# Linear attention: state products with stationary queries, selector products for the own results, new state in another bank, queries spread on GpSimd

### What is the reference?

```python
# first block: "cosine" attention
q_prime, k_prime = relu(q), relu(k)
q_cos, q_sin = q_prime * cos_w, q_prime * sin_w      # by position
k_cos, k_sin = k_prime * cos_w, k_prime * sin_w
context = einsum(q_cos, cumsum(k_cos x v)) + einsum(q_sin, cumsum(k_sin x v))
norm = einsum(q_cos, cumsum(k_cos)) + einsum(q_sin, cumsum(k_sin))
output = context / (norm[..., None] + EPS)
# second block
qf = softplus(q) * (g + 1e-06)
kf = softplus(k)
num = einsum('bhtd,bhtde->bhte', qf, cumsum(kf x v))
den = einsum('bhtd,bhtd->bht', qf, cumsum(kf)) + 1e-06
out = num / den[..., None]
```

### What does the change do?

The product of state and queries has the queries stationary and the state moving, so that its result has tokens along the partitions and goes straight to bank 7 (`CONTEXT`). The own results are alone in bank 6; after the copy to `oT` four products with a constant 0/1 selector (`compact`) add them to bank 7, in place of the four transposes. The new state goes to bank 7 too, beside the context, instead of bank 2. The own results and the masks come in two halves. GpSimd makes `Qbd` (queries spread over a block diagonal) and `qcs` in place of VectorE. The order of the parts changes on TensorE, ScalarE and VectorE.

```diff
--- before.py
+++ after.py
@@ -121,6 +121,7 @@
         hold = sb("hold", [P, TPB], scope=early)
         hm9 = sb("hm9", [P, 2 * HEADS, HD + 1], scope=early)
         low = sb("low", [P, EXPERTS, EXPERTS], scope=early)
+        compact = sb("compact", [P, 4 * (HD + 1)], scope=early)
         vaug = sb("vaug", [P, HEADS, VW], scope=early)
         attn = ExitStack()
         ht = sb("ht", [P, P], scope=attn)
@@ -279,7 +280,7 @@
             (ident[:, :], a["ident"]),
             (wq0[:, :], a["qkv_w"]), (bqk0[:, :], a["bqk0"]), (bkv0[:, :], a["bkv0"].broadcast_to([P, 2 * C])),
             (wo0[:, :], a["out_w"]), (cols0[:, :], a["cols0"]), (hmask[:, :], a["hmask"]), (hold[:, :], a["hold"]),
-            (hm9[:, :, :], a["hm9"]),
+            (hm9[:, :, :], a["hm9"]), (compact[:, :], a["compact"]),
             (cmask[:, :, :], a["cmask"]), (ccol[:, :, :], a["ccol"]),
             (crow[:, :, :], a["crow"].unsqueeze(0).broadcast_to([P, 2, L])),
             (mw1[:, :], a["mlp_w1"]), (mw2[:, :, :], a["mlp_w2"]),
@@ -430,6 +431,8 @@
         def la_project_pe(pe, i, n, cosine):
 
             pe.wait_ge(a_ht, n + 2)
+            pe.wait_ge(a_qf, n + 1)
+            pe.wait_ge(a_kf, n + 1)
             wq, wk = (wq0[:, 0:C], wq0[:, C:2 * C]) if cosine else (wl1[:, 0, :], wl1[:, 1, :])
             pe.matmul(PS[:, 0, 0:P], wq, ht[:, :], start=True, stop=True)
             pe.matmul(PS[:, 0, P:2 * P], wk, ht[:, :], start=True, stop=True).then_inc(a_qk, 1)
@@ -448,7 +451,7 @@
             pe.wait_ge(a_kf, n + 2)
             pe.wait_ge(a_qf, n + 2)
             pe.wait_ge(a_bd, n + 2)
-            pe.wait_ge(a_stm, n + 1)
+            pe.wait_ge(a_pm, 2 * n + 1)
             for q in range(4):
                 if q == 1 and older:
                     pe.wait_ge(a_done, n - 2 + 2)
@@ -456,39 +459,47 @@
                 pe.matmul(PS[:, 2 + q, :], kf[r, :], Qbd[r, :, :].rearrange("p h t -> p (h t)"),
                           start=True, stop=True).then_inc(a_s, 1)
 
+        EACH = HEADS * (HD + 1)
+        CONTEXT = PS[:, 7, 0:EACH].rearrange("p (h v) -> p h v", v=HD + 1)
+
         def la_earlier_pe(pe, i, n, kinds):
 
-            pe.wait_ge(a_oc, n + 1)
+            pe.wait_ge(a_ctx, n + 1)
             pe.wait_ge(a_state, n + 1)
             pe.wait_ge(a_qcs, n + 2)
-            for q in range(4):
-                for c in range(kinds):
-                    mm = pe.matmul(PS[:, 6, q * P:(q + 1) * P],
-                                   state[:, c, 4 * q:4 * q + 4, :].rearrange("p h v -> p (h v)"),
-                                   qcs[:, c, :], start=(q == 0 and c == 0), stop=False, skip_group_check=True)
+            for c in range(kinds):
+                mm = pe.matmul(CONTEXT, qcs[:, c, :], state[:, c, :, 0:HD + 1], start=(c == 0), stop=False,
+                               skip_group_check=True)
             mm.then_inc(a_in, 1)
 
-        def la_own_pe(pe, i, n, kinds):
-
-            w = HEADS * (HD + 1)
-            pe.wait_ge(a_v, n + 2)
-            pe.wait_ge(a_pm, 2 * n + 3)
-            for h in range(HEADS):
+        def la_own_pe(pe, i, n, part):
+
+            if part == 0:
+                pe.wait_ge(a_oc, n + 1)
+                pe.wait_ge(a_v, n + 2)
+            pe.wait_ge(a_pm, 2 * n + 2 + part)
+            for h in range(8 * part, 8 * part + 8):
                 r = VW * (h % 4)
                 mm = pe.matmul(PS[r:r + VW, 6, (h // 4) * P:(h // 4 + 1) * P], vaug[:, h, :], Pm[:, h, :],
-                               start=False, stop=(h == HEADS - 1), skip_group_check=True)
-            mm.then_inc(a_o, 1)
+                               start=True, stop=True)
+            if part == 1:
+                mm.then_inc(a_o, 1)
+
+        def la_new_pe(pe, i, n, kinds):
+
             pe.wait_ge(a_ktok, n + 2)
             for c in range(kinds):
-                mm = pe.matmul(PS[:, 2, c * w:(c + 1) * w], ktok[:, c, :], vaug[:, :, 0:HD + 1], start=True, stop=True)
+                mm = pe.matmul(PS[:, 7, (c + 1) * EACH:(c + 2) * EACH], ktok[:, c, :], vaug[:, :, 0:HD + 1], start=False, stop=True,
+                               skip_group_check=True)
             mm.then_inc(a_st, 1)
 
         def la_otok_pe(pe, i, n):
 
             pe.wait_ge(a_oc, n + 2)
-            pe.wait_ge(a_ctx, n + 1)
+            pe.wait_ge(a_stm, n + 2)
             for q in range(4):
-                mm = pe.transpose(PS[:, 7, q * P:(q + 1) * P], oT[:, q, :], ident[:, :])
+                mm = pe.matmul(PS[:, 7, q * 4 * (HD + 1):(q + 1) * 4 * (HD + 1)], oT[:, q, :], compact[:, :],
+                               start=False, stop=(q == 3), skip_group_check=True)
             mm.then_inc(a_ot, 1)
 
         def la_ctx_pe(pe, i, n, newer):
@@ -500,23 +511,29 @@
 
         def la_pe(pe, i, n, A, B_, C_, cosine):
             kinds = 2 if cosine else 1
+            if A:
+                la_project_pe(pe, i, n, cosine)
             if B_:
                 la_scores_pe(pe, i - 1, n - 1, C_)
             if C_:
                 la_otok_pe(pe, i - 2, n - 2)
-            if A:
-                la_project_pe(pe, i, n, cosine)
             if B_:
+                la_own_pe(pe, i - 1, n - 1, 0)
                 la_earlier_pe(pe, i - 1, n - 1, kinds)
+                la_new_pe(pe, i - 1, n - 1, kinds)
+                la_own_pe(pe, i - 1, n - 1, 1)
             if C_:
                 la_ctx_pe(pe, i - 2, n - 2, B_)
-            if B_:
-                la_own_pe(pe, i - 1, n - 1, kinds)
 
         def la_act(act, i, n, A, B_, C_, cosine):
             if A:
                 act.wait_ge(a_kv, n + 1)
                 act.activation(ht[:, :], XSF[:, ds(i * P, P)], ACT.Copy).then_inc(a_ht, 1)
+            if C_:
+                act.wait_ge(a_o, n - 2 + 2)
+                act.wait_ge(a_ot, n - 2 + 1)
+                act.activation(oT[:, :, :].rearrange("p a t -> p (a t)"), PS[:, 6, :], ACT.Copy).then_inc(a_oc, 1)
+            if A:
                 act.wait_ge(a_qk, n + 2)
             if A and cosine:
                 act.wait_ge(a_bd, n + 1)
@@ -540,30 +557,24 @@
                 act.wait_ge(a_ct, n - 2 + 2)
                 dst = XSA if cosine else H
                 act.activation(dst[:, ds((i - 2) * P, P)], PS[:, 3, 0:P], ACT.Copy).then_inc(a_done, 1)
-            if B_:
-                act.wait_ge(a_o, n - 1 + 2)
-                act.wait_ge(a_ot, n - 1 + 1)
-                act.activation(oT[:, :, :].rearrange("p a t -> p (a t)"), PS[:, 6, :], ACT.Copy).then_inc(a_oc, 1)
-
-        def la_mask_dve(dve, i, n, cosine):
+
+        def la_mask_dve(dve, i, n, q, cosine):
             dve.wait_ge(a_o, n + 1)
-            for q in range(2):
-                dve.wait_ge(a_s, 4 * n + 2 * q + 3)
-                dve.tensor_tensor(Pm[:, 8 * q:8 * q + 8, :],
-                                  PS[:, 2 + 2 * q:4 + 2 * q, :].rearrange("p b (h t) -> p (b h) t", t=P),
-                                  cmask[:, 0 if cosine else 1, :].unsqueeze(1).broadcast_to([P, 8, P]),
-                                  ALU.mult).then_inc(a_pm, 1)
+            dve.wait_ge(a_s, 4 * n + 2 * q + 3)
+            dve.tensor_tensor(Pm[:, 8 * q:8 * q + 8, :],
+                              PS[:, 2 + 2 * q:4 + 2 * q, :].rearrange("p b (h t) -> p (b h) t", t=P),
+                              cmask[:, 0 if cosine else 1, :].unsqueeze(1).broadcast_to([P, 8, P]),
+                              ALU.mult).then_inc(a_pm, 1)
 
         def la_norm_dve(dve, i, n):
 
             dve.wait_ge(a_ot, n + 2)
-            o = PS[:, 7, :].rearrange("p (h v) -> p h v", v=VW)
-            dve.tensor_scalar(nrm[:, :], o[:, :, HD], 1e-6, None, ALU.add).then_inc(a_nrm, 1)
+            dve.tensor_scalar(nrm[:, :], CONTEXT[:, :, HD], 1e-6, None, ALU.add).then_inc(a_nrm, 1)
             dve.wait_ge(a_nrm, n + 2)
             dve.reciprocal(rec[:, :], nrm[:, :]).then_inc(a_rec, 1)
             dve.wait_ge(a_rec, n + 2)
             dve.wait_ge(a_ct, n + 1)
-            dve.tensor_tensor(ctxt[:, :].rearrange("p (h d) -> p h d", d=HD), o[:, :, 0:HD],
+            dve.tensor_tensor(ctxt[:, :].rearrange("p (h d) -> p h d", d=HD), CONTEXT[:, :, 0:HD],
                               rec[:, :].unsqueeze(2).broadcast_to([P, HEADS, HD]), ALU.mult).then_inc(a_ctx, 1)
 
         def la_queries_dve(dve, i, n, cosine):
@@ -577,17 +588,19 @@
                 dve.wait_ge(a_qcs, n + 1)
 
                 dve.scalar_tensor_tensor(qf[:, :], H[:, ds(i * P, P)], 1e-6, qsp[:, :], ALU.add, ALU.mult).then_inc(a_qf, 1)
-            dve.wait_ge(a_qf, n + 2)
-            dve.wait_ge(a_s, 4 * n + 1)
-            dve.tensor_tensor(Qbd[:, :, :], qf[:, :].unsqueeze(1).broadcast_to([P, 4, P]),
+
+        def la_queries_pool(pool, i, n, cosine):
+            wait_apart(pool, a_qf, n + 2)
+            wait_apart(pool, a_s, 4 * n + 1)
+            pool.tensor_tensor(Qbd[:, :, :], qf[:, :].unsqueeze(1).broadcast_to([P, 4, P]),
```

(21 more changed lines are left out.)

### What does the profiler show before the change?

How to read it: one execution, slowest core, us unless ns; L and a number is a source line. 1 busy time by engine, 2 the same in 40 slices (tenths; PEclk the granted TensorE clock), 3 DMA queues, 4 the chain that set the end, 5 groups by cost and what they waited for, 6 DMA issues and landing times.

```text
span 4650.0 us, 163259 instructions
## 1 busy us (share of the span) xinstructions
PE 4067.6 (87%) x67192; PEld 2651.4 (57%) x67192; DVE 3138.8 (68%) x3954; ACT 2402.5 (52%) x3366; POOL 1928.1 (41%) x1854
## 2 busy tenths in 40 slices
PE   6886777777999879998799987999879998799997
PEld 4752223544777447774377753677536776367762
DVE  4752334876888458884588855788548886478864
ACT  3223444334666446664466654566445665456654
POOL 0000000005666146662366633666326664166650
PEclk9998889998999899999999998999999999999998
DMA  2000110002233112231132220232202323023220
GB/s 85 0 0 0 55 55 37 0 0 60 72 74 79 37 42 73 72 77 51 31 74 73 73 63 22 71 76 72 73 14 70 76 72 82 5 72 74 73 72 18
DMA packets 142936, 247.25 MB, mean 53 GB/s; under 512 B 35873, under 2 KB 38689, under 8 KB 140641
## 3 DMA queue, kind: packets, MB, share of 16 engines
q1 hardware_dynamic: 142816, 245.41, 20.3%
HBM read 41.72 MB, written 2.23 MB: 9 GB/s over the span
## 4 chain that ended last, share of the span: by engine, by line
PE 74%; DVE 8%; issue 7%; ACT 6%; POOL 2%; SPq 1%; DMA 1%; DVEq 0%; ACTq 0%; POOLq 0%; PEldq 0%
PE PS L933 21%; PE PS L953 14%; PE PS L1018 8%; PE PS L1009 6%; PE PS L994 5%; PE PS L1310 2%; PE PS L456 2%; PE PS L987 2%; PE PS L1300 1%; PE PS L478 1%; PE PS L466 1%; PE PS L1303 1%; ACT gl L1318 1%; PE PS L774 1%; DVE ve L351 1%
## 5 line engine op out<-in xcount | busy, mean ns | idle before, releaser
L933 PE MATMUL PS<-Wqkv,xt 128*128 128x512 f32 x2304 | 1121.0, 610 | 123.9 <-POOL xt L1171 54.4
L1125 DVE TENSOR_TENSOR m<-PS,ropel 128x1024 f32<-128x1024 f32 x768 | 904.4, 1220 | 463.0 <-ACT sqk L1029 277.9
L1178 POOL TENSOR_TENSOR m<-m 128x512 f32<-128x512 f32 x384 | 490.0, 1276 | 714.2 <-DVE m L1125 714.2
L1185 POOL TENSOR_TENSOR m<-m,rqk 128x1024 f32<-128x1024 f32 x384 | 722.5, 1902 | 107.7 <-ACT rqk L1074 107.7
L933 PEld LDWEIGHTS PS<-Wqkv,xt 128*128 128x128 f32 x2304 | 404.5, 196 | 430.3 <-issue 358.1
L953 PEld LDWEIGHTS PS<-ident,m 128*128 128x128 f32 x3072 | 366.4, 143 | 218.9 <-issue 170.8
L1179 POOL TENSOR_TENSOR m<-m 128x512 f32<-128x512 f32 x384 | 488.4, 1272 | 0.0
L1115 DVE TENSOR_REDUCE ss<-sqk 128x16 f32<-128x1024 f32 x384 | 448.4, 1209 | 0.0
L1018 PE MATMUL PS<-OTs,Wo 128*128 128x128 f32 x3072 | 413.2, 289 | 24.1 <-issue 17.4
L953 PE MATMUL PS<-ident,m 128*128 128x128 f32 x3072 | 406.6, 276 | 11.7 <-POOL m L1185 11.7
L1018 PEld LDWEIGHTS PS<-OTs,Wo 128*128 128x128 f32 x3072 | 374.0, 198 | 45.3 <-issue 20.6
(11 more groups left out here) (211 smaller groups left out, 6799.6 us busy)
## 6 DMA issues: line engine op xcount, KB each, us to landing
Vp<-vst SPq DMA_DIRECT2D x1152, 128.0 KB, 2.4
Vp<-vst SPq DMA_DIRECT2D x768, 64.0 KB, 2.0
weight<-spread SPq DMA_DIRECT2D x8, 2048.0 KB, 6.9
Wqkv<-in_Wqkv SPq DMA_DIRECT2D x6, 1536.0 KB, 6.6
Wo<-in_Wo SPq DMA_DIRECT2D x6, 512.0 KB, 6.6
X<-in_xT SPq DMA_DIRECT2D x1, 2048.0 KB, 9.8
out_xT<-X SPq DMA_DIRECT2D x8, 256.0 KB, 2.1
W<-in_W SPq DMA_DIRECT2D x6, 341.0 KB, 3.0
```

The source lines that it names most:

```text
L933: mm = pe.matmul(PS[:, bank + j, :], x, Wqkv[:, c0:c0 + GW], start=True, stop=True)
L1125: ins = dve.tensor_tensor(heads(product[:, k, :], DH), heads(two_banks((BQ, BK)[k]), DH), table, ALU.mult)
L1178: pool.tensor_tensor(r[:, :, 0:mid], r[:, :, 0:mid], w[:, :, mid:DH], ALU.add)
L1185: pool.tensor_tensor(r, r, rqk[:, half, k * HEADS:(k + 1) * HEADS].unsqueeze(2).broadcast_to([P, HEADS, DH]), ALU.mult).then_inc((t_rotq, ...
```

### What were the times without the change?

| | |
|---|---|
| time, median of 3 | 4646.11 us (4645.69 to 4655.11) |
| profiled execution | 4651.85 us, span 4650.0 us, mean granted clock 0.954 |
| TensorE busy over the span | 4067.6 us (87%) |
| VectorE, ScalarE, GpSimd busy | 3138.8 us (68%), 2402.5 us (52%), 1928.1 us (41%) |
| first mask to last mask of the linear attentions | starts at 71.5 us and 1010.9 us, with MLP, experts and preparation between |
| 100 to 300 us (cosine stage), in each 100 us | TensorE 89 us, VectorE 77 us, ScalarE 22 us busy, clock 1.00 |
| 800 to 1000 us (second stage), in each 100 us | TensorE 79 us, VectorE 82 us, ScalarE 39 us busy, clock 1.00 and 0.98 |
| one mask of half of the heads (L552), 128x1024 | 1.22 us |

### Did it help?

The kernel now needs 3.4% more time.

The changed kernel takes 4812.59 us (median of 4, 4798.25 to 4815.82), the kernel before 4650.61 us (median of 4): 1.0341 times as long, 95% interval 1.0313 to 1.0368. That is 162 us more, where 43 had been forecast.

A forecast was written before the change was run, and what follows sets the result against it. The prediction took a new chain through transpose, copies and projection to bound both linear-attention stages: +0.15 and +1.20 us a pass, over 32 passes each 5 + 38 = +43 us, giving 4689 us, range 4660 to 4720.

The forecast's parts named there:

- What bounds each stage before: Linear-attention stages before the change: TensorE limits the 7.60 us cosine pass, a closed chain the second stage's 7.05 us pass.
- The new chain: Both stages, through late context transpose, copies and projection: 7.75 us a cosine pass (+0.15), 8.25 us a second-stage pass (+1.20).
- GpSimd: Both stages: its spreading, about 1.3 us, and its small multiplies have more than 5 us a pass and cost nothing.
- The gain on TensorE: Cosine pass: earlier-state products fall from 1.95 to about 0.6 us; selector products give about 0.25 us back.
- The other side: First mask after two scores, copies overlapping waits: cosine pass about 6.9 us, second stage 7.05, total 4624 us; faster 0.09.

### Why was the prediction wrong: the chain was right, its clock and the code behind it were not?

The main cause of the slowdown lies in the second linear attention, which takes 98.1 of the 161 us between the two profiled executions, and it has two parts: a chain that the new order closes (39.5 us), and the fall of TensorE's granted clock that the waits in this chain bring about (58.6 us). Another 49.5 us is lost in the six layers behind, in code that the change does not touch.

- **What bounds each stage before.** The prediction said that TensorE bounds the cosine pass of 7.60 us, and a closed chain over the masks the second stage's 7.05 us. The chains before bear this out, but for one thing: in the cosine stage TensorE's work is itself part of a closed chain, with 0.85 us a pass in which it waits for the new state on VectorE (26.2 us over the stage). That shorter state products alone bring nothing in the second stage follows from its chain before, in which they do not stand; no run had them alone.
- **The new chain.** It said that the context transpose, put last on TensorE, makes copy out, copy in and the next projection wait for the second half of the own results, and that this gives 7.75 us a cosine pass and 8.25 us a second-stage pass. Measured: 7.86 us in the cosine stage, which grew by 7.0 us (5 forecast). In the second stage, with throw-away products in TensorE's waits, which hold the clock at 1.00 and leave the chain as it is, the passes take 8.26 us and the stage 256.1 us, 39.5 more than before (38 forecast). That the sums come so close is in part luck, for their terms miss in both directions: in this pass the scores took 1.15 us to the first mask (1.45 forecast), norm and queries 1.51 (1.66), the second half of the own results 0.65 (0.5), the two copies with their latency 1.12 (0.82) and the projection 1.11 (1.0). With the transpose moved ahead again the kernel took 4715.6 us for 4812.6, and with the queries behind the second mask 4745.7 us. The chain sets the stage.
- **The step that failed first: every duration was taken at full clock.** The second stage after the change has a mean granted clock of 0.73, where it had 0.98. Of the two levels, 2.4 and 1.2 GHz, it takes turns: the two products of the query projection took 0.46 us in one pass and 0.77 us in the next, the scores 1.95 to 2.1 us where full clock gives 1.15. In such a pass TensorE waits 1.26 us for the second mask and 1.16 us for the copy of the next tile. Filling these two waits with useless work brought the clock to 1.00 and the stage from 314.7 to 256.1 us: 58.6 us, more than the whole forecast, which had no term for the clock. In the cosine stage TensorE waits only for that copy (1.10 us) and a little for the first mask (0.33 us), and the clock stayed at 1.00. The Trainium skill, page "TensorE: Matmul & The Clock Gate", section "Part 1: The HAM clock gate", says that the throttled state is the default and activity releases it, with just two levels; the trace agrees, with 1.00 where the waits were filled and 0.73 where they were not.
- **The second step that failed: nothing outside the changed stages was counted.** The part behind the second stage grew from 3639.1 to 3688.6 us at nearly the same busy times. TensorE stood still 1.0 to 2.7 us at a time in the middle of rows of equal products, in the first passes of a layer and at its end, 76.5 us in all for 54.3 before. The changed kernel has 51 TensorE instructions fewer ahead of the layers (1531 for 1582, counted in the program, each loop body once). With 52 useless ones put in front of the layers the kernel took 4764.7 us and this part 3630.8 us, with the attention stages at 243.6 and 310.9 us, nearly as slow as without them (243.0 and 314.7); with 120 useless ones inside the code of the second stage the part took 3635.9 us. So the place of TensorE's code is the cause. The pauses lie on code transfers: 43 of 47 overlap a 16 KB transfer on the profile's instruction queue, and from 1270.5 to 1640 us there is neither transfer nor pause. The kernel before makes 101 such transfers behind the stage as well; what differs is how long TensorE stands still for them. No row names the engine that a transfer is for, so that they carry TensorE's code is concluded from these times. The page "Runtime: NRT & Kernel Launch" of the Trainium skill, section "Instruction fetch mechanics", says that each engine fetches its code in blocks ahead of execution, and that crossing a block is mostly hidden; the trace shows the blocks of 16 KB, but here pauses of 1.0 to 2.7 us at them are not hidden, and their sum changes with the place of the code, so the measurement decides.
- **GpSimd.** The prediction said that its spreading has room and costs nothing. It took 1.04 us and two small products 0.87 us in a pass of 7.86 us, and it is in none of the chains that were read. In the second stage, from 820 to 1100 us, it waited 243.5 us for VectorE's queries. Right.
- **The gain on TensorE.** Forecast 1.95 to 0.6 us for the state products of a cosine pass, and 0.25 us back for the selector; measured 0.77 us, and the selector's eight instructions 1.08 us for 0.66, so 0.4 us back. TensorE's busy time in the cosine stage fell from 209.8 to 197.0 us. The state products stand in the cosine chain of both kernels (1.78 us of it before, 0.77 after), so this gain is real. What outweighs it is that the first mask, the norm and the two copies (1.21, 0.75 and 1.09 us) now stand in that chain, where the wait for the new state (0.83 us) stood.
- **The other side.** A first mask that starts after two of the four scores was held out as the way to a faster kernel. It did not come: in the cosine stage 1.20 us pass from the start of the scores to the mask, and all four scores take 1.14 us.
- **Open.** The 5.7 us more between the two stages: that part took 484.0 to 492.5 us in the six kernels, which all run the same work there, so it may be mere spread. It was not pursued. Of the 49.5 us behind the stages, the unattributed waits explain 22.7 us (93.1 to 115.8), and TensorE's longer busy time, at a clock of 0.95 for 0.96, 13.6 us, with the output products of the layers alone 19.3 us longer (432.5 for 413.2). Another 10.3 us stand as idle time ahead of the mask products (L1007), of which this trace holds 192 records where the one before holds 384. With the transpose moved ahead, where the code lies in the same place and the records are complete, the part took 39.4 us more than before, of which 23.0 are pauses and 15.0 busy time. Why the pauses are longer at this place of the code than at the others stays open.

### What carries over to other kernels?

Close the loop before you sum: when parts of a software pipeline change places on one in-order engine, follow the last of them through every in-order queue to the first of the next pass, at both levels of TensorE's clock. If the new loop leaves TensorE more waits than the old one, price the stage also at the lower clock; an experiment that fills the waits with useless products tells the two costs apart in one run. And compare the untouched part of the program too: a few dozen instructions more or less ahead of large unrolled loops moved this one by 50 us, and padding is a cheap control for it.

### What was not expected of the hardware?

- Useless work made the kernel 111 us faster: 59 us by the clock, 53 us by the place of the code behind.
- The part behind the stages took 3678.5 to 3690.4 us in three kernels with TensorE's code of the layers at instruction 1531 of its stream, and 3630.8, 3635.9 and 3639.1 us with it at 1583, 1651 and 1582.
- Moving three VectorE operations of 0.29 us each, 28 us in all, gave 71.5 us, since the clock rose from 0.73 to 0.93 with it.
